# First norm in three groups by tile, first root on ScalarE, first weight subtraction in halves, second W1 sooner

**Profiler page.** How to read it: one execution, slowest core, us unless ns; L and a number is a source line. 1 busy time by engine, 2 the same in 40 slices (tenths; PEclk the granted TensorE clock), 3 DMA queues, 4 the chain that set the end, 5 groups by cost and what they waited for, 6 DMA issues and landing times.

```text
span 134.2 us, 2906 instructions; the slowest of 8 cores (132.0 to 134.2 us)
## 1 busy us (share of the span) xinstructions
PE 125.7 (94%) x1038; PEld 107.7 (80%) x1038; DVE 91.2 (68%) x241; ACT 85.7 (64%) x180; POOL 38.9 (29%) x69
## 2 busy tenths in 40 slices
PE   5997999999999999999999999799979999999972
PEld 4765998989899999999998867578757777787631
DVE  0497989898566678788656679769839686781131
ACT  4117695864640869732698895668757868689840
POOL 3252433658078888200005980000030000000000
PEclk9999999999999999999999999999999999999998
DMA  3999995000000019984850156437730000000002
GB/s 80 230 295 301 296 344 174 0 0 0 7 0 0 0 53 308 272 196 129 210 152 15 33 176 143 121 78 170 170 72 5 0 0 5 0 0 0 5 16 62
DMA packets 6811, 13.82 MB, mean 103 GB/s; under 512 B 1172, under 2 KB 2814, under 8 KB 6670
## 3 DMA queue, kind: packets, MB, share of 16 engines
q1 hardware_dynamic: 6634, 13.62, 37.2%
q10 hardware_dynamic: 164, 0.02, 0.1%
HBM read 7.22 MB, written 1.74 MB: 67 GB/s over the span
## 4 chain that ended last, share of the span: by engine, by line
PE 66%; DVE 18%; issue 5%; ACT 4%; POOL 3%; DMA 2%; DVEq 0%; ACTq 0%
PE banks L1149 64%; DMA x_tok<-x_dram 2%; DVE actT L996 2%; POOL ln L705 2%; DVE stats L878 2%; DVE mx L1084 1%; DVE gt L925 1%; DVE zs L935 1%; DVE xst L873 1%; PE banks L1385 1%; DVE moments L857 1%; POOL zl L732 1%; ACT experts L533 1%; DVE mx L1081 1%; PE banks L1246 1%
## 5 line engine op out<-in xcount | busy, mean ns | idle before, releaser
L533 ACT ACTIVATE experts<-banks 128x512 f32<-128x512 f32 x48 | 27.1, 599 | 8.1 <-PE banks L1149 7.1
L1084 DVE TENSOR_REDUCE mx<-banks 128x2 f32<-128x768 f32 x28 | 25.8, 953 | 8.1 <-PE banks L1149 7.8
L611 ACT ACTIVATE sil<-banks,pack 128x384 f32<-128x384 f32 (+1 forms) x32 | 16.8, 527 | 18.0 <-PE banks L1149 17.8
L1149 PE MATMUL banks<-xh,W1s 128*128 128x384 f32 (+1 forms) x128 | 25.6, 321 | 0.3 <-DVE actT L996 0.2
L996 DVE SCALAR_TENSOR_TENSOR actT<-banks,pack,sil 128x384 f32<-128x384 f32 (+1 forms) x32 | 17.3, 548 | 6.8 <-ACT sil L611 6.3
L1149 PE MATMUL banks<-experts,actT 128*128 128x128 f32 x160 | 20.6, 276 | 0.0
L1149 PEld LDWEIGHTS banks<-xh,W1s 128*128 128x128 f32 x128 | 19.5, 190 | 1.2 <-ACT xh L483 0.5
L1149 PEld LDWEIGHTS banks<-experts,actT 128*128 128x128 f32 x160 | 19.5, 191 | 0.2 <-issue 0.2
L1149 PE MATMUL banks<-xl,W1s 128*128 128x384 f32 (+1 forms) x64 | 14.7, 311 | 0.0
L981 DVE SCALAR_TENSOR_TENSOR x_tok<-banks,w,x_tok 128x128 f32<-128x128 f32 x40 | 11.8, 345 | 3.7 <-PE banks L1149 2.9
L709 POOL TENSOR_TENSOR W1s<-experts,W1s 128x512 fp32r<-128x512 f32 x7 | 9.1, 1306 | 13.9 <-ACT W1s L475 12.2
(11 more groups left out here) (223 smaller groups left out, 203.8 us busy)
## 6 DMA issues: line engine op xcount, KB each, us to landing
experts<-experts_dram SPq DMA_DIRECT2D x7, 384.0 KB, 10.7
qp<-qp SPq DMA_DIRECT2D x1, 1792.0 KB, 9.0
W1s<-kz SPq DMA_DIRECT2D x2, 624.0 KB
pack<-pack_dram SPq DMA_DIRECT2D x1, 1028.0 KB, 14.3
W1s<-kz SPq DMA_DIRECT2D x2, 432.0 KB
pack<-pack_dram SPq DMA_DIRECT2D x1, 578.5 KB, 7.5
W1s<-k_held SPq DMA_DIRECT2D x4, 144.0 KB
W1s<-kz SPq DMA_DIRECT2D x2, 192.0 KB
```

Of the source, the lines that this page charges most:

```text
L533: S.activation(pT[:, n % 8, :], bank[score_bank(n)[0]], ACT.Exp).then_inc(p_ready, 1)
L611: S.activation(sil[:, u % 2, 0:n], bank[2 * (u % 2)][:, 0:n], ACT.Silu, bias=b1[:, j, e:e + 1]).then_inc(sil_ready, 1)
L1084: V.tensor_reduce(best, scores.rearrange("p (k r n) -> p r k n", k=3, r=2), AX.XY, ALU.max).then_inc(a_used, 1)
L1149: return pe.matmul(o, l, r_, start=first, stop=last, **k)
```

**Starting point.**

| | before |
|---|---|
| time, median of 3 runs | 135.96 us (135.71 to 135.98) |
| profiled execution: span of the slowest core | 134.2 us |
| spans of the 8 cores | 132.0 to 134.2 us |
| TensorE matmul busy | 125.7 us, 94% of the span |
| VectorE, ScalarE, GpSimd busy | 91.2, 85.7, 38.9 us |
| busy tenths of TensorE in the first four of 40 slices | 5, 9, 9, 7 |

**Task.**

```python
xn = _layernorm(x)                                   # (x - mean) / sqrt(var + 1e-5)
x = x + _L0_attn_ref(xn, ...) + _L0_ffn_ref(xn, W1, b1, W2, b2, Wr, br)
xn = _layernorm(x)
x = x + _L1_attn_ref(xn, ...) + _L1_ffn_ref(xn, ...)

def _L0_attn_ref(x, ...):                            # running sums over the tokens
    z = jnp.cumsum(x, axis=1) / counts
    ...
def _L0_ffn_ref(x, W1, b1, W2, b2, Wr, br):          # 8 experts, the best 2 of each token
    topk_val, topk_idx = jax.lax.top_k(xf @ Wr + br, 2)
    scores = jax.nn.softmax(topk_val, axis=-1)
    h = jnp.einsum('nd,edh->enh', xf, W1) + b1[:, None, :]
    a, g = jnp.split(h, 2, axis=-1)
    out_e = jnp.einsum('enh,ehd->end', _silu(a) * g, W2) + b2[:, None, :]
    ...
```

**Modification.** x's first three tiles come in three transfers (tile 1 on ScalarE's queue), tiles 3 and 4 in one, and tiles 5 to 7 in one behind expert 0. Statistics and aggregation of tiles 0 to 2 follow each arrival; their root is a Sqrt on ScalarE and a reciprocal on VectorE, in place of GpSimd's power. Tiles 5 to 7 are a norm group of their own: statistics behind the low part of chunk 1, the rest behind the third expert product. Transposes wait by tile. GpSimd's first subtraction is done in two halves, with a root between them. W1 of expert 1 is transferred ahead of W2 of expert 0, and copied before the first Silu. There are 13 warm-up matmuls ahead of the transposes, before 17.

```diff
--- before.py
+++ after.py
@@ -33,11 +33,11 @@
 NX = NO + ST
 CHUNKS = ((0, 3), (3, 5))
 R_AT = (4, 2)
-WARM = (8, 9, 2)
+WARM = (7, 6, 2)
 LN2_AT = 5
 X2B = (6, 3)
 SCALE = float(np.float32(1) / np.sqrt(np.float32(HD)))
-LN1 = (slice(0, 3), slice(3, NX))
+LN1 = (slice(0, 3), slice(3, NTL), slice(NTL, NX))
 KW = 3 * P
 HG = 4
 GH = NH // HG
@@ -205,7 +205,7 @@
 
         stats, ln = sb("stats", [P, NX, 6]), sb("ln", [P, 7, NX])
         moments = sb("moments", [P, NX, 2])
-        power, warm = sb("power", [P, NX]), sb("warm", [P, 1])
+        power, warm, eps = sb("power", [P, NX]), sb("warm", [P, 2]), sb("eps", [P, 1])
         xst, gsum = sb("xst", [P, NX, D]), sb("gsum", [P, 3, D])
         ones = sb("ones", [P, 512])
         xnT, z, zs = sb("xnT", [P, TOK]), sb("z", [P, TOK]), sb("zs", [P, TOK])
@@ -275,9 +275,10 @@
         oT = free[:, 10 * 512:11 * 512].rearrange("p (k q) -> p k q", k=PAIRS)
 
 
-        xo_in, xh_ready, xn2h_ready = sem("xo_in"), sem("xh_ready"), sem("xn2h_ready")
+        xh_ready, xn2h_ready = sem("xh_ready"), sem("xn2h_ready")
         first_in, warm_done = sem("first_in"), sem("warm_done")
-        x_in, early_in, pack0_in, pack1_in = sem("x_in"), sem("early_in"), sem("pack0_in"), sem("pack1_in")
+        x_in, x_rest_in = [sem(f"x_in{t}") for t in range(3)], [sem(f"x_rest_in{k}") for k in range(2)]
+        early_in, pack0_in, pack1_in = sem("early_in"), sem("pack0_in"), sem("pack1_in")
         small_in, rcount_in, b1_in = sem("small_in"), sem("rcount_in"), sem("b1_in")
         expert_in = [sem(f"expert_in{e}") for e in range(E)]
 
@@ -294,6 +295,7 @@
         turned_ps, turned_sb = sem("turned_ps"), [sem(f"turned_sb{t}") for t in range(2)]
 
         var_ready, root_ready = sem("var_ready"), sem("root_ready")
+        first_moments, first_root = sem("first_moments"), sem("first_root")
         ln_ready, xn_ready, xno_ready, gsum_ready = sem("ln_ready"), sem("xn_ready"), sem("xno_ready"), sem("gsum_ready")
         xT_ps, gT_ps, xT_ready, xl_ready = sem("xT_ps"), sem("gT_ps"), sem("xT_ready"), sem("xl_ready")
         scan_ready, z_ready = sem("scan_ready"), sem("z_ready")
@@ -376,14 +378,16 @@
 
         @block.sync
         def _(sp):
-            sp.dma_start(x[:, LN1[0], :], a["x"][:, LN1[0], :]).then_inc(x_in, 16)
+            for t in (0, 2):
+                sp.dma_start(x[:, t, :], a["x"][:, t, :]).then_inc(x_in[t], 16)
             sp.dma_start(early[:, :], a["early"]).then_inc(early_in, 16)
             sp.dma_start(experts[:, 0, 0:2 * HF], a["experts"][0][:, 0:2 * HF]).then_inc(first_in, 16)
-            sp.dma_start(x[:, LN1[1], :], a["x"][:, LN1[1], :]).then_inc(xo_in, 16)
-            for e in range(E):
+            sp.dma_start(x[:, LN1[1], :], a["x"][:, LN1[1], :]).then_inc(x_rest_in[0], 16)
+            for e in (1, 0, *range(2, E)):
                 part = slice(0 if e else 2 * HF, 2 * HF + 2 * D)
                 sp.dma_start(experts[:, e, part], a["experts"][e][:, part]).then_inc(expert_in[e], 16)
-                if e == 1:
+                if e == 0:
+                    sp.dma_start(x[:, LN1[2], :], a["x"][:, LN1[2], :]).then_inc(x_rest_in[1], 16)
                     sp.dma_start(pack0[:, 0:B1], a["pack0"][:, 0:B1]).then_inc(pack0_in, 16)
                 if e == 3:
                     sp.dma_start(rcount[:, :], a["rcount"]).then_inc(rcount_in, 16)
@@ -545,14 +549,19 @@
 
             wk = Walk()
 
+            act.dma_start(x[:, 1, :], a["x"][:, 1, :]).then_inc(x_in[1], 16)
             act.wait_ge(g_chain, 1)
-            S.activation(warm[:, :], power[:, 0:1], ACT.Silu).then_inc(warm_done, 1)
+            S.activation(warm[:, 0:1], eps[:, :], ACT.Sqrt).then_inc(warm_done, 1)
             act.wait_ge(warm_done, 1)
             act.dma_start(pack0[:, B1:], a["pack0"][:, B1:]).then_inc(b1_in, 16)
             act.dma_start(UTb[R + 1:, :], a["b2"]).then_inc(small_in, 16)
             act.dma_start(bias2[:, :], a["bias2"]).then_inc(small_in, 16)
+            act.wait_ge(first_moments, 1)
+            S.activation(ln[:, 2, LN1[0]], moments[:, LN1[0], 1], ACT.Sqrt, bias=eps[:, :]).then_inc(first_root, 1)
+            S.activation(warm[:, 1:2], eps[:, :], ACT.Silu)
             high(0)
             xh_out(0)
+            high(1)
 
             def weights_out():
                 act.wait_ge(pack0_in, 16)
@@ -566,7 +575,7 @@
 
             def others():
 
-                act.wait_ge(ln_ready, 2)
+                act.wait_ge(ln_ready, 1)
                 for t in range(NTL, NX):
                     S.activation(xst[:, t, :], x[:, t, :], ACT.Identity, scale=ln[:, 5, t:t + 1],
                                  bias=ln[:, 6, t:t + 1]).then_inc(xno_ready, 1)
@@ -610,8 +619,6 @@
                             act.wait_ge(h_used, u - 1)
                         S.activation(sil[:, u % 2, 0:n], bank[2 * (u % 2)][:, 0:n], ACT.Silu,
                                      bias=b1[:, j, e:e + 1]).then_inc(sil_ready, 1)
-                        if u == 0:
-                            high(1)
                         if u == 1:
                             xT_out(0)
                             xh_out(1)
@@ -695,6 +702,7 @@
         def _(pool):
             G_ = nc.gpsimd
             link = Chain(pool, g_chain)
+            link(G_.memset(eps[:, :], EPS))
             link(G_.memset(power[:, :], -0.5))
             G_.memset(qa[:, 0, :].bitcast(F32), 0.0).then_inc(warm_ready, 1)
             G_.memset(ones[:, :], 1.0)
@@ -709,13 +717,20 @@
                 G_.tensor_tensor(W1l[e], experts[:, e, 0:2 * HF], W1h[e].bitcast(F32),
                                  ALU.subtract).then_inc(w1l_ready, 1)
 
-            root(LN1[0], 1)
-            pool.wait_ge(xn_ready, 1)
-            low(0)
-            root(LN1[1], 2)
+            def low_half(j):
+                pool.wait_ge(w1h_ready, 1)
+                whole, high, rest = (t.rearrange("p (h j m) -> p h j m", h=2, j=2)[:, :, j, :]
+                                     for t in (experts[:, 0, 0:2 * HF], W1h[0].bitcast(F32), W1l[0]))
+                G_.tensor_tensor(rest, whole, high, ALU.subtract).then_inc(w1l_ready, 1)
+
+            pool.wait_ge(xn_ready, 3)
+            low_half(0)
+            root(LN1[1], 1)
+            low_half(1)
+            root(LN1[2], 2)
             low(2)
 
-            pool.wait_ge(xn_ready, 2)
+            pool.wait_ge(xn_ready, NTL)
             pool.wait_ge(xno_ready, ST - 1)
             G_.tensor_tensor(gsum[:, 0, :], xst[:, NO, :], xst[:, NO + 1, :], ALU.add)
             link(G_.tensor_tensor(gsum[:, 1, :], xst[:, NO + 2, :], xst[:, NO + 3, :], ALU.add))
@@ -878,26 +893,38 @@
                     last = V.bn_stats(stats[:, t, :], x[:, t, :])
                 return last
 
+            def first_inverse_sd():
+
+                var, r, s0, rstd = (ln[:, k, LN1[0]] for k in (1, 2, 3, 5))
+                V.tensor_scalar(var, moments[:, LN1[0], 1], EPS, None, ALU.add)
+                dve.wait_ge(first_root, 1)
+                link(V.reciprocal(r, r))
+                link(V.tensor_tensor(s0, r, r, ALU.mult))
+                link(V.scalar_tensor_tensor(out=s0, in0=s0, scalar=-0.5, in1=var, op0=ALU.mult, op1=ALU.mult))
+                link(V.scalar_tensor_tensor(out=rstd, in0=s0, scalar=1.5, in1=r, op0=ALU.add, op1=ALU.mult))
+
             def normalise1(c):
-                inverse_sd(LN1[c], c + 1)
-                dve.sem_inc(ln_ready, 1)
                 for t in range(*CHUNKS[c]):
-                    last = normalise(xst, t)
-                last.then_inc(xn_ready, 1)
+                    normalise(xst, t).then_inc(xn_ready, 1)
 
             def x_low(c):
                 dve.wait_ge(xh_ready, c + 1)
                 V.tensor_tensor(xl[:, cols[c]], bank[6 + c][:, 0:width[c]], xh[:, cols[c]].bitcast(F32),
                                 ALU.subtract).then_inc(xl_ready, 1)
 
-            dve.wait_ge(x_in, 16)
-            link(statistics(*CHUNKS[0]))
-            variance(LN1[0])
+            for t in range(*CHUNKS[0]):
+                dve.wait_ge(x_in[t], 16)
+                link(statistics(t, t + 1))
+                last = V.bn_aggr(moments[:, t, :], stats[:, t, :])
+            last.then_inc(first_moments, 1)
+            dve.wait_ge(first_moments, 1)
+            first_inverse_sd()
             normalise1(0)
-            dve.wait_ge(xo_in, 16)
-            link(statistics(CHUNKS[0][1], NX))
+            dve.wait_ge(x_rest_in[0], 16)
+            link(statistics(*CHUNKS[1]))
             variance(LN1[1])
             x_low(0)
+            inverse_sd(LN1[1], 1)
             normalise1(1)
 
             def best_one():
@@ -1002,7 +1029,13 @@
                                             ALU.subtract).then_inc(w1l1_ready, 1)
                         if u == 1:
                             x_low(1)
+                            dve.wait_ge(x_rest_in[1], 16)
+                            link(statistics(NTL, NX))
+                            variance(LN1[2])
```

(9 more changed lines are left out.)

**Forecast.** It took the first norm, then VectorE's nearly gapless program up to the routing difference, to bound the kernel: 1.9 - 1.9 + 0.3 + 0.5 = 0.8 us gained, carried to the end by TensorE; 135.2 us, range 134.2 to 136.2.

**After the run.** The edit cost 1.3% of the run time.

The changed kernel took 137.77 us (median of 4, 137.36 to 138.63) where the kernel before took 135.84 us: a ratio of 1.0133, 95% interval 1.0092 to 1.0173. It is slower, and it was forecast faster.

The account below looks back on a forecast made before the run.

Parts of the forecast that it names:

- 1.9 us gained at x's low part: Ahead of x's low part: copy to xh begins near 7.0 instead of 8.54, low part near 7.5 instead of 9.40.
- 1.9 us more work on VectorE: Between low part and routing: statistics of three tiles 0.68 us, aggregation and addition about 0.5, four small steps about 0.8.
- 0.3 us of shorter waiting: On VectorE: it waits 0.3 us less for the GpSimd root of tiles 3 and 4.
- 0.5 us of a collision avoided: VectorE's one-element carry, 1.05 us beside GpSimd's subtraction, may fall clear of it: 0 to 0.9 us, summed as 0.5.
- the shorter head: Start to x's low part: root on ScalarE, transposes and copies by tile, fewer statistics ahead; 1.9 us gained.
- The root itself: First norm, root on ScalarE: about 1.1 us behind the last arriving tile, one reciprocal included.
- the four small steps: Late norm on VectorE, before the routing: 0.17 us and a gap each, about 0.8 us together.
- The rival that the prediction named: Late norm holds ScalarE at three normalisations, weight copy and Silu queued behind; subtractions collide anew: 136.4 us; slower 0.16.

**Why the prediction was wrong.**

The prediction set 1.9 us gained at x's low part against 1.9 us more work on VectorE, added 0.3 us of shorter waiting and 0.5 us of a collision avoided, and came to 0.8 us gained at the routing difference, 135.2 us in all. The kernel took 137.77 us where 135.84 was before, 1.33% more; a second set of runs gave 0.9% more. Times below are start times, as means of the eight cores of one profiled execution, where nothing else is said.

**The main cause.** The norm of tiles 5 to 7 was moved out of VectorE's early, partly idle stretch into the one that is serial up to the routing difference. From the low part of chunk 1 to that difference the kernel before took 8.30 us (mean of eight cores). It was 9.90 in two executions of the changed kernel, 9.91 and 9.90 in the changed kernel with transfers put back, and 9.89 with the late norm put alone into the kernel before; with the late norm left out of the changed kernel it was 8.31, with the transfers as changed and as before. That is 1.6 us. Leaving it out brought the changed kernel from a ratio of 1.0133 (1.0089 the second time) to 0.9962, 135.29 us. TensorE waits behind this chain and passes it on: in the slowest core its long run of matmuls begins 2.23 us later, and the two long runs are as long as before.

The late norm is a loss because nothing pays for it. Put alone into the kernel before, it cost the same 1.6 us late, but 0.8 us came back ahead of the low part of chunk 1, and the kernel took 136.62 us beside 136.26, a ratio of 1.0015 (0.9979 to 1.0051) that isn't told apart from none. In the changed kernel only 0.25 us came back there, and the shorter head that was to pay the rest gave nothing.

**The step that failed: the 1.9 us gained at the head.** The prediction let the copy to `xh` begin near 7.0 us and the low part near 7.5. They began at 8.15 and 9.59, before at 8.51 and 9.42; in a second execution of the changed kernel the low part began at 9.34. Nothing clear of the movement between executions was gained. The root itself came about as forecast: from the last tile's statistics to the end of the reciprocal it took 1.02 us in the slowest core (4.42 to 5.44), forecast 1.1. What stands between it and the low part was wrong, in three points:

- It took it that the transfers would land as before. Three small transfers in place of one, one of them on ScalarE's queue, left the transfer rate under 50 GB/s for 1.0 to 1.5 us of the stretch from 3 to 6 us in the three profiled executions that had them, and for 0.2 to 0.6 us in the five that had one. With only these put back in one transfer the low part started at 8.52, 1.1 us sooner, and the kernel took 136.54 us, 1.0057 of before. Even then the head gave 0.9 us against the kernel before, not 1.9. How much time this is worth isn't settled: against the second runs of the change it is 0.3%, within the intervals, and without the late norm it was nothing (135.29 and 135.15). Whether the sizes or the second queue make the gap wasn't tried.
- It overlooked a wait in program order. It counted that the statistics of three tiles no longer stand ahead of the low part of chunk 0 on VectorE, but not that the wait for tiles 3 and 4 still does. In the slowest core `xh` was complete at 8.52, tiles 3 and 4 let go at 9.44, and the low part started at 10.32.
- It took ScalarE's chain for level with VectorE's, with a root early enough. Where the first three tiles came in one transfer again, root, table load (1.28 us), a Silu and the 0.62 us copy followed almost without a gap, and `xh` started 2.4 us after the root did in the slowest core, 7.81 as a mean, where 7.0 was forecast. The Trainium skill, ScalarE: Activation LUTs, "What ACT_TABLE_LOAD costs", states about 1283 ns for the load and adds a drain of about 1380 ns for every switch of sets. The load was 1.28 us here; the drain isn't seen: the root ended at 5.23 and the load began at 5.24, the next operation 1.30 us after that. So the load counts for 1.28 us here.

**The bill on VectorE came out about right, in part by luck.** The forecast was 1.9 us more work (its own terms, 0.68, 0.5 and 0.8, make 1.98), less 0.5 for the carry, a one-element step of the running sums that had run beside GpSimd's subtraction: 1.4 net. Measured were 1.6 net, from two larger figures, read in the slowest cores. Statistics, aggregation and addition pushed the running sums back by 1.1 us, as forecast; the four small steps took 1.5 us and not 0.8, because the first of them collided with a subtraction on GpSimd and took 0.75 us instead of 0.17. Against these 2.6 us, the carry fell clear altogether (0.16 us instead of 1.05), and another 0.2 us were saved further on.

**The shorter wait for the root of tiles 3 and 4** was put at 0.3 us. The stretch between the two low parts shrank by 0.24 to 0.25 us, from 4.46. The size agrees, but by luck. With the late norm alone in the kernel before it shrank by 0.8 us, to 3.68: VectorE's wait for the root fell from 0.83 to 0.36 us, and a step of 0.2 us moved away. In the changed kernel about 0.5 of this is lost again, as the second half of GpSimd's split subtraction now runs beside the first step behind that root. In the slowest core it started at 11.18, the step at 11.23, and the step took 0.70 us instead of 0.17. This is read from the traces; no run undid the halves by themselves. The Trainium skill, SBUF — State Buffer, "Who interferes with whom", says that a VectorE operation with two inputs in SBUF contends with a GpSimd one that reads SBUF, and calls the port pair that they share an exclusive lock. By that rule the step ends when the subtraction does, and the trace agrees: 11.93 and 11.92.

**Summed at the routing difference**, in us: low part +0.2 (forecast -1.9), between the low parts -0.2 (-0.3), the late stretch +1.6 (+1.4). That is 1.5 us lost instead of 0.8 gained, and the time rose by 1.9 us: the core that was latest at the z copy was 1.6 us later there (30.54 against 28.90), and where the last 0.3 us arise stays open. In the second execution of the changed kernel the z copy came 1.3 us later than before (29.56 against 28.28), beside 1.2 us more time. The rival that the prediction named had ScalarE held at its three normalisations, and subtractions colliding anew. The hold is there (1.38 us idle for the late norm's last step, in the slowest core), but VectorE works without a longer wait than 0.2 us through the late stretch, so it isn't what lengthens it. The new collisions are there too, two of about 0.55 us each, and are in the stretches above.

**What to carry to other kernels.**

Work on an engine that is partly idle early and serial later is cheap where it stands: before moving it, add up what the later stretch has between its waits, as the moved work lengthens that stretch (by 1.6 us here), while the place it leaves gives back only what wasn't waiting anyway. When a head is shortened, list for each step the latest of all its inputs, transfers and the other engines' program order with them; a root that was 1.0 us sooner in the slowest core didn't bring x's low part sooner, because W1, tiles 3 and 4 and a table load came later. Splitting a transfer to get its first tile sooner can delay those behind it, so read the landing of the ones that follow.

**What the runs showed of the hardware.**

Tile 0 in a transfer of its own was used 0.6 us sooner (3.33 against 3.96 us, means). In the kernels that had the three small transfers, a gap of 1.0 to 1.5 us at under 50 GB/s followed. The landings also move between executions and cores by about a microsecond: in one execution of the changed kernel tiles 3 and 4 were first used at 8.05 us on some cores and at 9.46 on another.

In the changed kernel an operation of VectorE on two or three elements per partition took 0.69 to 0.76 us on every one of the eight cores, four times its usual 0.17, where it started behind a GpSimd subtraction; the carry, which started 0.07 us ahead of one in the slowest core, took 0.16 on all eight. One such collision stands in both kernels and so isn't part of the difference: a routing step of 0.20 us took 1.19 us behind a GpSimd subtraction, at 20.29 us before and at 22.55 after, and it lies on the chain to the routing difference.
